# Output stage of an early-fusion embedding kernel in 23 groups of 384 tokens, and the last stores of three stages awaited one stage later

## The chip, the cores and the metric

The kernel runs on one core of a Trainium2 chip as one program. The metric is the device time of one execution in microseconds (us). A core has five engines with instruction queues of their own: PE (matrix multiply), DVE (vector), ACT (activation functions), POOL (GpSimd) and SP, which here only issues DMAs and waits. They meet through semaphores.

## The reference

A batch of B = 32 samples has 196 image tokens and 77 text tokens each, N = 273, so 32 x 273 = 8736 tokens of D = 192. Image patches of five shifted copies are normalised and embedded; text tokens run through one transformer layer; both are joined, and an attention block with 8-bit fake quantisation and a feed-forward block follow:

```python
h = concatenate([tok_ref(x, ...), txt_ref(x_txt, ...)], axis=1)
h = h + attn_ref(layernorm(h), w_qkv, b_qkv, w_proj, b_proj)
h = h + ffn_ref(layernorm(h), W1, b1, W2, b2, A1_W, A1_b, A2_W, A2_b, G_W, mids)
...
out = fake_quant(out) @ fake_quant(w_proj) + b_proj        # end of attn_ref
...
patch_out = _gelu(patch_tokens @ moe0_W1 + moe0_b1) @ moe0_W2 + moe0_b2
cls_out = ...   # the first six tokens of a sample: gated pairs of experts A1, A2
```

The output stage of the kernel computes the last line of `attn_ref` with its residual, the layer norm, and `patch_out` with its residual, for all tokens; the class stage then overwrites the first six tokens of each sample.

## The kernel before, in words

The program is a row of stages, each a function with its own block and its own tiles and semaphores: setup, image (`image_phase`), text (`text_phase`), scales, quantise, head scales, qkv, row, product, output (`output_phase`) and class (`class_phase`). Tensors pass from stage to stage in DRAM (`kept_H`, `kept_Y`, `kept_OT` in the profile) or in tiles of the dictionary C. At a block's end every engine drains its queue and meets the others at a barrier (rows with the block's own line: L254 image, L543 text, L1050 scales, L2095 output, L2504 class); then `Mem.clear` (L97 to L99) clears the stage's semaphores, and a second barrier follows. A store whose semaphore belongs to a stage must be awaited before that, and its tile is free for the next stage's use: so SP waits at the end of the image stage for the stores of h and y (L279, L280), of the text stage (L558, L559), and of the output stage (L2130, L2131). In the image stage POOL issues the stores itself; in the text and output stages SP does (L552, L557, L2125).

The output stage works on `GROUP_TOKENS` = 336 tokens at a time, 26 groups. A token group is laid out as GP = 112 partitions of 3 tokens for the element-wise work and as 336 columns for the matmuls that have tokens as moving columns. The steps of a group, with their lines: SP loads `ot` and `hin` (L2106 to L2108); ACT's `enlarge` (L2168) and DVE's `quantize` (L2351) round the attention output; PE's `project` (L2230, six matmuls); DVE's `norm` (L2365 residual, L2370 to L2376 statistics), POOL's power (L2139), DVE's `scale_norm` (L2384, y); PE's `turn` (L2240 and L2242, six transposes); ACT's `take_turned` (L2175, L2176) and DVE's `low_parts` (L2391, L2392) split the turned y into a high and a low half-precision part; PE's `fc1` for six blocks f of 128 hidden units (L2256, five matmuls of G moving columns each); ACT's `gelu` (L2188) and `high` (L2197) and DVE's `split` (L2398); PE's `fc2` (L2272, nine matmuls for each f, weights of GP columns, 192 moving columns; for f = 0 after three bias matmuls, L2265); DVE's `finish` (L2407); SP's store (L2125).

The order on PE is written by hand. One body, for a group and its neighbours:

```python
before(it, s, 4)                 # fc2 of the group before, f = 4
if exists(it, s, 1):
    project(it, s, 1)            # next group
fc1(it, s, 0)
before(it, s, 5)
fc1(it, s, 1)
fc1(it, s, 2)
fc1(it, s, 3)
fc2(it, s, 0)
fc1(it, s, 4)
fc1(it, s, 5)
fc2(it, s, 1)
fc2(it, s, 2)
if exists(it, s, 1):
    turn(it, s, 1)               # next group
fc2(it, s, 3)
```

`f0` means the five fc1 matmuls with f = 0, and so on. f0 waits for `low_parts` of its group; every fc1 waits for one of two PSUM banks, which gelu frees; the turn waits for y. Groups 0 and 1 are written out, 2 to 21 run as a loop of two bodies, 22 to 25 are written out again. SP loads four groups ahead, after a group's first 2 loads and the class stage's weights (`a1`, `a2`, `load_class_inputs` at L2000 to L2008) on the same queue.

Of the kernel before, what the change touches and what calls it, by code (L numbers as in the profile page):

```python
# [9 lines left out]
F32 = mybir.dt.float32  # L10
# [180 lines left out]
def image_phase(nc, T, C):  # L191
# [4 lines left out]
    with ExitStack() as ctx:  # L196
# [20 lines left out]
        h = m.sb("h", [128, TILES, D])  # L217
# [4 lines left out]
        y = m.sb("y", [128, TILES, D])  # L222
# [26 lines left out]
        h_stored = m.sem("h_stored")  # L249
        y_stored = m.sem("y_stored")  # L250
# [3 lines left out]
        with nc.Block() as block:  # L254

            @block.sync
            def _(sp):
# [21 lines left out]
                sp.wait_ge(h_stored, 16 * STEPS)  # L279
                sp.wait_ge(y_stored, 16 * STEPS)  # L280
# [172 lines left out]
def text_phase(nc, T, C):  # L453
# [6 lines left out]
    with ExitStack() as ctx:  # L460
# [41 lines left out]
        ho = m.sb("ho", [NTXT, TG, D])  # L502
        yo = m.sb("yo", [NTXT, TG, D])
# [34 lines left out]
        h_stored = m.sem("h_stored")  # L538
        y_stored = m.sem("y_stored")
# [3 lines left out]
        with nc.Block() as block:  # L543

            @block.sync
            def _(sp):
# [11 lines left out]
                sp.wait_ge(h_stored, 16 * B)  # L558
                sp.wait_ge(y_stored, 16 * B)  # L559
# [467 lines left out]
def scales(nc, T, C):  # L1027
# [4 lines left out]
    with ExitStack() as ctx:  # L1032
# [17 lines left out]
        with nc.Block() as block:  # L1050

            @block.sync
            def _(sp):
                sp.wait_ge(wint_ready, 1)
                sp.wait_ge(parts_ready, 1)
                sp.dma_start(wint[D2:D2 + 3, 1, :], parts[:, :, :].rearrange("o r n -> o (r n)")).then_inc(parts_placed, 16)
                sp.wait_ge(parts_placed, 16)

# [929 lines left out]
GROUP_TOKENS = 336  # L1988
GP = GROUP_TOKENS // 3
GROUPS = TOKENS // GROUP_TOKENS  # L1990
# [20 lines left out]
def output_phase(nc, T, C):  # L2011
# [3 lines left out]
    G = GROUP_TOKENS  # L2015
    FIRST, LAST = 1, (GROUPS - 4) // 2
    with ExitStack() as ctx:
# [19 lines left out]
        out = m.sb("out", [GP, 2, 3, D])  # L2037
# [36 lines left out]
        stored = [m.sem(f"stored{s}") for s in range(2)]  # L2074
        vchain = m.sem("vchain")

        def exists(it, s, k):

            return not isinstance(it, int) or 2 * it + s + k < GROUPS

# [4 lines left out]
        def steps(eng, body):  # L2085
# [5 lines left out]
            for it in range(LAST, GROUPS // 2):  # L2091
                for s in range(2):
                    body(it, s)

        with nc.Block() as block:  # L2095

            @block.sync
            def _(sp):

                def load(it, s, k):  # L2100

                    q, m = (s + k) % 2, it * 2 + (s + k)
                    if not (isinstance(m, int) and m < 2):
                        sp.wait_ge(big_done, m - 1)
                        sp.wait_ge(h2_done, m - 1)
                    sp.dma_start(ot[:, q, 0, :], T["OT"][0:128, bass.ts(m, G)]).then_inc(ot_loaded[q], 16)  # L2106
                    sp.dma_start(ot[0:D2, q, 1, :], T["OT"][128:D, bass.ts(m, G)]).then_inc(ot_loaded[q], 16)
                    sp.dma_start(hin[:, q, :, :].rearrange("p i d -> p (i d)"),  # L2108
                                 T["H"].rearrange("(r i) d -> r (i d)", i=3)[bass.ts(m, GP), :]).then_inc(hin_loaded[q], 16)
# [11 lines left out]
                def body(it, s):  # L2121
# [3 lines left out]
                    sp.dma_start(T["out"].rearrange("(r i) d -> r (i d)", i=3)[bass.ts(it * 2 + s, GP), :],  # L2125
# [3 lines left out]
                for s in range(2):  # L2129
                    sp.wait_ge(stored[s], 8 * GROUPS)  # L2130
                sp.wait_ge(C["experts_loaded"], 32)  # L2131
# [88 lines left out]
            def _(pe):  # L2220
# [87 lines left out]
                for f in (4, 5):  # L2308
                    fc2(GROUPS // 2 - 1, 1, f)

            @block.vector
            def _(v):
# [130 lines left out]
                for it in range(LAST, GROUPS // 2):  # L2443
                    for s in range(2):
                        body(it, s)
                split(GROUPS // 2 - 1, 1, 5)
                finish(GROUPS // 2 - 1, 1)


def class_phase(nc, T, C):  # L2450
# [5 lines left out]
    with ExitStack() as ctx:  # L2456
# [47 lines left out]
        with nc.Block() as block:  # L2504

            @block.sync
            def _(sp):
                sp.wait_ge(out_ready, 1)
                for a in range(A):
# [47 lines left out]
            def _(pe):  # L2557
                pe.wait_ge(loaded, 16 * NLOAD)
                pe.wait_ge(oq_ready, 1)
# [113 lines left out]
def attention_and_mlp(nc, T, C):  # L2673
    with ExitStack() as ctx:
# [8 lines left out]
        C["class_loaded"] = m.sem("class_loaded")  # L2683
        with ExitStack() as until_output:
# [13 lines left out]
        C["a2"] = m.sb("a2", [128, 5 * FT, D])  # L2698
        C["cl"] = {"b1": m.sb("class_b1", [128, 5 * FT]), "gw": m.sb("class_gw", [128, 2, 2 * NCLS]),
# [41 lines left out]
def program(nc, T):  # L2741

    with ExitStack() as ctx:
# [12 lines left out]
        C["tx_loaded"] = m.sem("tx_loaded")  # L2756
        C["wf"], C["wpf"], C["bqkv"] = m.sb("wf", [128, 2, 3 * D]), m.sb("wpf", [128, 2, D]), m.sb("bqkv", [1, 3 * D])
        C["wmx"] = m.sb("wmx", [128, 3])
        with ExitStack() as first:
# [5 lines left out]
                       "pos": text_sb("pos", [NTXT, D])}  # L2765
            C["idx"] = first.enter_context(nc.sbuf_tensor("c_idx", [NTXT, B], I32))
# [104 lines left out]
```

## Time and profile before

| | |
|---|---|
| Median of 3 runs | 1846.61 us (1846.56 to 1846.76) |
| The profiled execution | 1845.87 us, its span 1844.1 us |
| Mean granted clock of PE | 0.839 of full speed |
| Busy share of the span | PE 76%, DVE 77%, ACT 69%, POOL 26% |
| Output stage, from its first load's issue to its last store's issue | 1485.60 to 1788.4 us |

The profile's busy shares are means over stages with different limits: the row and product stages run in the middle of the span, where PE is granted half its clock; in the output stage it is granted all of it. What a change in the output stage is worth is read from that stage's own timeline: on PE, each row is a matmul with its start, and the distance between starts is what one costs. Of the boundaries between stages the rows of the sequencers tell (engine names with a q): a DRAIN or a wait that ends last there holds all five engines.

### The profile page before, as it was taken

The numbers are of one execution on the slowest core, as the hardware profiler recorded it, in microseconds if no ns is written. First come the engines' busy times: TensorE is split into PE (matmuls) and PEld (weight loads), VectorE is DVE, ScalarE is ACT, GpSimd is POOL, SyncE is SP. The second block draws the span as 40 slices with busy tenths as digits, with TensorE's granted clock in tenths as the row PEclk, the third lists the DMA queues.
The fourth block names the chain that finished last, engine by engine and source line by source line (L and its number), as shares of the span: only waits on it lengthen the run. The fifth ranks groups of instructions, "written<-read, shape, count | busy, mean of one in ns | idle before, by whom it ended". The sixth has DMA issues, their size and how long they took to land. (4 is left out here: it accounts for less than half of the span.)

```text
span 1844.1 us, 35921 instructions
## 1 busy us (share of the span) xinstructions
PE 1400.7 (76%) x10631; PEld 1047.7 (57%) x10631; DVE 1427.6 (77%) x3041; ACT 1264.1 (69%) x3048; POOL 471.2 (26%) x1051
## 2 busy tenths in 40 slices
PE   6999489999997377954444444449999949999977
PEld 5999378888886255721111111125555538888867
DVE  4788557776676487989999999989999947887861
ACT  1776344444443386979999999959999936777752
POOL 6211211111110000223333333326666700010100
PEclk9999789999999688975555555559999969999998
DMA  8877100000000033731011111013333362222210
GB/s 184 242 232 243 45 1 7 11 10 10 10 11 11 20 104 101 261 132 37 27 37 37 34 30 37 27 54 102 100 100 101 89 216 69 67 84 67 69 39 4
DMA packets 88777, 141.13 MB, mean 77 GB/s; under 512 B 12968, under 2 KB 70267, under 8 KB 88577
## 3 DMA queue, kind: packets, MB, share of 16 engines
q1 hardware_dynamic: 84545, 128.36, 24.1%
q0 software_dynamic: 3552, 11.53, 1.9%
q8 instruction: 40, 0.66, 0.1%
q10 hardware_dynamic: 608, 0.31, 0.1%
q14 instruction: 32, 0.26, 0.1%
HBM read 94.36 MB, written 45.80 MB: 76 GB/s over the span
## 5 line engine op out<-in xcount | busy, mean ns | idle before, releaser
L1513 PE MATMUL rw_ps<-rw_qk 32*128 32x273 bf16 x768 | 138.1, 404 | 222.5 <-DVE rw_sums L1545 139.1
L1579 ACT ACTIVATE rw_ps<-rw_ps,rw_nb 128x273 f32<-128x273 f32 x608 | 290.5, 523 | 15.6 <-POOL rw_nb L1480 14.3
L1538 DVE TENSOR_REDUCE rw_nm<-rw_ps 128x2 f32<-128x546 f32 x448 | 292.4, 698 | 11.0 <-PE rw_ps L1513 11.0
L1870 ACT ACTIVATE pr_e<-pr_ps 128x819 f32<-128x819 f32 x288 | 234.0, 854 | 31.1 <-PE pr_ps L1814 22.5
L1513 PEld LDWEIGHTS rw_ps<-rw_qk 32*128 32x128 bf16 x768 | 39.6, 99 | 320.7 <-DVE rw_sums L1545 154.2
L1946 DVE TENSOR_SCALAR pr_p<-pr_e 128x822 bf16<-128x822 f32 x288 | 178.2, 665 | 22.3 <-ACT pr_e L1870 12.8
L1579 ACT ACTIVATION_READ_ACCUMULATOR rw_ps<-rw_ps,rw_nb 128x1 f32 x608 | 163.7, 269 | 0.0
L1814 PE MATMUL pr_ps<-pr_q,raw_tiles 128*128 128x273 bf16 x864 | 151.4, 285 | 12.0 <-DMA pr_q<-kept_QK 11.5
L1480 POOL TENSOR_TENSOR rw_nb<-rw_nm,c_sc 128x2 f32<-128x2 f32 x448 | 86.1, 194 | 268.5 <-DVE rw_nm L1538 268.5
L377 PE MATMUL im_psx<-im_weff,im_xt 120*128 120x193 f32 x784 | 136.9, 334 | 0.7 <-DVE im_bias L400 0.7
L377 PEld LDWEIGHTS im_psx<-im_weff,im_xt 120*128 120x128 f32 x784 | 131.5, 194 | 1.0 <-DVE im_bias L400 1.0
L2272 PE MATMUL out_ps<-fin_w2h,out_hh 128*112 128x192 f16 x468 | 115.9, 248 | 8.7 <-DVE out_hl L2398 8.7
L2188 ACT ACTIVATE out_act_out<-out_ps,fin_b 128x336 f32<-128x336 f32 x156 | 83.0, 533 | 48.9 <-PE out_ps L2256 47.3
L2272 PE MATMUL out_ps<-fin_w2l,out_hh 128*112 128x192 f16 x468 | 115.8, 247 | 0.0
L2272 PE MATMUL out_ps<-fin_w2h,out_hl 128*112 128x192 f16 x468 | 115.8, 247 | 0.0
L1577 ACT ACTIVATE rw_ps<-rw_ps,rw_nb 128x273 f32<-128x273 f32 x256 | 113.6, 511 | 0.0
L1814 PEld LDWEIGHTS pr_ps<-pr_q,raw_tiles 128*128 128x128 bf16 x864 | 70.5, 98 | 63.6 <-issue 21.2
L1833 PE MATMUL pr_ps<-pr_p,raw_tiles 128*128 128x273 bf16 x576 | 100.9, 284 | 6.3 <-POOL raw_tiles L141 2.9
L1545 DVE TENSOR_REDUCE rw_sums<-rw_ps 128x2 f32<-128x546 f32 x128 | 93.0, 727 | 14.9 <-ACT rw_ps L1577 14.6
L141 POOL TENSOR_TENSOR raw_tiles<-pr_vt,c_one 32x48 bf16<-32x48 bf16 (+1 forms) x192 | 98.5, 513 | 18.9 <-POOL raw_tiles L141 6.2
L2398 DVE SCALAR_TENSOR_TENSOR out_hl<-out_act_out,c_sc,out_hh 128x336 f16<-128x336 f32 x156 | 83.8, 564 | 17.1 <-ACT out_hh L2197 16.3
L2139 POOL TENSOR_TENSOR out_rstd<-out_var,c_nhalf 112x3 f32<-112x3 f32 x26 | 28.9, 1110 | 263.1 <-DVE out_var L2376 263.1
(407 smaller groups left out, 3579.4 us busy)
## 6 DMA issues: line engine op xcount, KB each, us to landing
im_xt<-in_xcol SPq DMA_DIRECT2D x49, 480.0 KB, 5.7
kept_QK<-qk_qko SPq DMA_DIRECT2D x64, 205.5 KB, 2.0
rw_qk<-kept_QK SPq DMA_DIRECT2D x32, 411.0 KB
raw_tiles<-kept_QK SPq DMA_DIRECT2D x128, 51.4 KB, 1.8
pr_q<-kept_QK SPq DMA_DIRECT2D x32, 205.5 KB, 2.6
qz_yt<-kept_Y SPq DMA_DIRECT2D x32, 204.8 KB
out_hin<-kept_H SPq DMA_DIRECT2D x26, 252.0 KB, 3.2
out<-out_out SPq DMA_DIRECT2D x26, 252.0 KB, 3.1
```

The source lines that it names most:

```text
L141: return pool.tensor_tensor(out, src, one.to_broadcast(list(src.shape)), ALU.mult)
L377: last = pe.matmul(psx[s][:, 0:D + 1], xt[:, s, k, :], weff[:, k, :], start=(k == 0), stop=(k == KT - 1))
L1513: ins = pe.matmul(ps[:, bank + c, 0:N], qk[r, s, 0, g, t * 128:(t + 1) * 128], qk[r, s, 1, g, 0:N], start=True, stop=True)
L1538: v.tensor_reduce(nm[:, s, columns(pair)], ps[:, bank:bank + w, 0:N], AX.X, ALU.max, negate=True).then_inc(maxed, 1)
L1545: v.tensor_reduce(zz[s][:, columns(PAIRS[u])], ps[:, bank_u:bank_u + 2, 0:N], AX.X, ALU.add).then_inc(summed[(n - LATER) % 4], 1)
L1577: ins = act.activation(scores, scores, ACT.Exp, bias=nb[:, s, i:i + 1], scale=alpha)
L1579: ins = act.activation(scores, scores, ACT.Exp, bias=nb[:, s, i:i + 1], scale=alpha, accum_out=zz[s][:, i:i + 1])
L1814: ins = pe.matmul(out, keys, q[:, s, g, 0:N], start=True, stop=True)
L1833: ins = pe.matmul(ps[:, 6, 0:N], v, probs, start=(n == 0), stop=(n == 3 * A_LAST + 2))
L1870: act.activation(e[:, w % 3, :, 0:N], ps[:, 3 * at:3 * at + 3, 0:N], ACT.Exp, scale=alpha).then_inc(exp_done[at], 1)
L1946: v.tensor_scalar(p[:, at, :, :].rearrange("p c n -> p (c n)"), e[:, at, :, :].rearrange("p c n -> p (c n)"), ROUND, ROUND, ALU.add, ALU.s ...
L2272: ins = pe.matmul(place(6, i), h[:, f, at], C[w][:, f, :], start=False, stop=(f == FT - 1 and part == 2), skip_group_check=True)
```

## The change

The output stage now takes 384 tokens at a time, GP = 128, in 23 groups. Since 23 x 384 = 8832 is 96 more than there are, the last group takes the last 384 tokens, 96 of which the group before has computed too; SP awaits that group's store before it stores the last. Groups 0 and 1 and 18 to 22 are written out, 2 to 17 run in the loop.

```diff
-GROUP_TOKENS = 336
+GROUP_TOKENS = 384
...
-GROUPS = TOKENS // GROUP_TOKENS
+GROUPS = -(-TOKENS // GROUP_TOKENS)
...
+    END = GROUPS - 1
...
+        def rows_of(m, size):
+
+            if isinstance(m, int) and m == GROUPS - 1:
+                return slice(TOKENS // (G // size) - size, TOKENS // (G // size))
+            return bass.ts(m, size)
+
...
-            for it in range(LAST, GROUPS // 2):
+            for it in range(LAST, END // 2 + 1):
...
-                    body(it, s)
+                    if it * 2 + s <= END:
+                        body(it, s)
...
-                    sp.dma_start(T["out"].rearrange("(r i) d -> r (i d)", i=3)[bass.ts(it * 2 + s, GP), :],
+                    if isinstance(it, int) and it * 2 + s == END:
+                        sp.wait_ge(stored[1 - s], 16 * ((END + 1) // 2))
+                    sp.dma_start(T["out"].rearrange("(r i) d -> r (i d)", i=3)[rows_of(it * 2 + s, GP), :],
...
-                    fc2(GROUPS // 2 - 1, 1, f)
+                    fc2(END // 2, END % 2, f)
```

The loads use `rows_of` in the place of `bass.ts` as the store does, and DVE's last split and finish take END as PE's last fc2 does. The stored tiles move out of the stages into C, so that they stay untouched while the next stage runs, with semaphores that outlive the stage. The waits for these stores move: image to the end of SP's text stage, text to the end of SP's scales stage, output to the class stage, ahead of the stores that overwrite class rows. The wait for the class experts' weights moves from SP's output stage to PE's class stage.

```diff
-        h = m.sb("h", [128, TILES, D])
+        h, y = C["image_h"], C["image_y"]
...
-        y = m.sb("y", [128, TILES, D])
...
-        h_stored = m.sem("h_stored")
-        y_stored = m.sem("y_stored")
+        h_stored, y_stored = C["image_stored"]
...
-                sp.wait_ge(h_stored, 16 * STEPS)
-                sp.wait_ge(y_stored, 16 * STEPS)
...
-        ho = m.sb("ho", [NTXT, TG, D])
-        yo = m.sb("yo", [NTXT, TG, D])
+        ho, yo = C["text_h"], C["text_y"]
...
-        h_stored = m.sem("h_stored")
-        y_stored = m.sem("y_stored")
+        h_stored, y_stored = C["text_stored"]
...
-                sp.wait_ge(h_stored, 16 * B)
-                sp.wait_ge(y_stored, 16 * B)
+                for stored in C["image_stored"]:
+                    sp.wait_ge(stored, 16 * STEPS)
...
+                for stored in C["text_stored"]:
+                    sp.wait_ge(stored, 16 * B)
```

```diff
-        out = m.sb("out", [GP, 2, 3, D])
+        out = C["output"]
...
-        stored = [m.sem(f"stored{s}") for s in range(2)]
+        stored = C["output_stored"]
...
-                for s in range(2):
-                    sp.wait_ge(stored[s], 8 * GROUPS)
-                sp.wait_ge(C["experts_loaded"], 32)
...
+                for s in range(2):
+                    sp.wait_ge(C["output_stored"][s], 16 * ((GROUPS - s + 1) // 2))
...
+                pe.wait_ge(C["experts_loaded"], 32)
...
+        C["output_stored"] = [m.sem(f"output_stored{s}") for s in range(2)]
...
+        C["output"] = m.sb("output", [GP, 2, 3, D])
...
+        C["text_h"], C["text_y"] = m.sb("text_h", [NTXT, TG, D]), m.sb("text_y", [NTXT, TG, D])
+        C["image_stored"] = m.sem("image_h_stored"), m.sem("image_y_stored")
+        C["text_stored"] = m.sem("text_h_stored"), m.sem("text_y_stored")
...
+            C["image_h"] = first.enter_context(nc.sbuf_tensor("c_image_h", [128, TILES, D], F32))
+            C["image_y"] = first.enter_context(nc.sbuf_tensor("c_image_y", [128, TILES, D], F32))
```

On PE nothing changes place within a group. These are project, f0 and the start of the following fc2 at one place of the output stage, first of before, then of the change (the last numbers are partitions or weight columns by moving columns; fin_ and c_ are tiles of C, out_ tiles of the stage):

```order
L2230 MATMUL out_ps<-c_wpint,out_oq 112x192 x6
L2256 MATMUL out_ps<-out_yh,fin_w1h 128x336
L2256 MATMUL out_ps<-out_yl,fin_w1h 128x336
L2256 MATMUL out_ps<-out_yh,fin_w1h 128x336
L2256 MATMUL out_ps<-out_yh,fin_w1l 128x336 x2
L2272 MATMUL out_ps<-fin_w2h,out_hh 112x192
L2272 MATMUL out_ps<-fin_w2h,out_hl 112x192
L2272 MATMUL out_ps<-fin_w2l,out_hh 112x192
```

```order
L2233 MATMUL out_ps<-c_wpint,out_oq 128x192 x6
L2259 MATMUL out_ps<-out_yh,fin_w1h 128x384
L2259 MATMUL out_ps<-out_yl,fin_w1h 128x384
L2259 MATMUL out_ps<-out_yh,fin_w1h 128x384
L2259 MATMUL out_ps<-out_yh,fin_w1l 128x384 x2
L2275 MATMUL out_ps<-fin_w2h,out_hh 128x192
L2275 MATMUL out_ps<-fin_w2h,out_hl 128x192
L2275 MATMUL out_ps<-fin_w2l,out_hh 128x192
```

Project and fc2 have 128 output rows where they had 112, with the same 192 columns; fc1 has 384 columns where it had 336; the number of instructions in a group is the same.

On SP, the end of the text stage and the whole scales stage (L1056 or L1050 is its small store), with the waits; a semaphore is printed by the first name under which the program has used it, and the branch at a block's end carries the waits ahead of it:

```order
L557 DMA kept_Y<-tx_yo 77x192 [waits im_multiplied3]
L557 DMA kept_Y<-tx_yo 77x192 x3
L547 REGISTER_ALU
L547 COMPARE_AND_BRANCH
L543 UNCONDITIONAL_BRANCH [waits im_multiplied5,im_multiplied4]
L1052 UNCONDITIONAL_BRANCH [waits barrier_Pool_Activation_PE_DVE_SP_release]
L1056 DMA c_wint<-qs_parts 3x1x576 [waits im_nmr_done,im_wsh_loaded7]
L1050 UNCONDITIONAL_BRANCH [waits im_x_loaded0]
```

```order
L551 DMA kept_Y<-c_text_y 77x192 [waits im_multiplied3]
L551 DMA kept_Y<-c_text_y 77x192 x3
L541 REGISTER_ALU
L541 COMPARE_AND_BRANCH
L537 UNCONDITIONAL_BRANCH [waits c_image_y_stored,c_image_h_stored]
L1046 UNCONDITIONAL_BRANCH [waits barrier_Pool_Activation_PE_DVE_SP_release]
L1050 DMA c_wint<-qs_parts 3x1x576 [waits im_x_loaded1,im_x_loaded0]
L1044 UNCONDITIONAL_BRANCH [waits c_text_y_stored,c_text_h_stored,im_x_loaded2]
```

The text stage's end awaits the image stores instead of its own, and the scales stage's end awaits the text stores behind its own small one. The end of the image stage (L254, now L252) has no wait left.

On SP again, from the end of the output stage's loop to the end of the class stage:

```order
L2088 REGISTER_ALU
L2088 COMPARE_AND_BRANCH
L2125 DMA out<-out_out 112x576 [waits im_multiplied5] x4
L2095 UNCONDITIONAL_BRANCH [waits se_loaded,im_ones_set,im_multiplied6]
L2506 UNCONDITIONAL_BRANCH [waits barrier_Pool_Activation_PE_DVE_SP_release]
L2511 DMA out<-cl_out 32x192 [waits im_taken2]
L2511 DMA out<-cl_out 32x192 x5
L2504 UNCONDITIONAL_BRANCH [waits im_taken3]
```

```order
L2131 DMA out<-fin_output 128x576 [waits im_ones_set] x4
L2131 DMA out<-fin_output 128x576 [waits im_wsh_loaded3,im_ones_set]
L2099 UNCONDITIONAL_BRANCH
L2510 UNCONDITIONAL_BRANCH [waits barrier_Pool_Activation_PE_DVE_SP_release]
L2517 DMA out<-cl_out 32x192 [waits im_wsh_loaded3,im_wsh_loaded2,im_taken4]
L2517 DMA out<-cl_out 32x192 x5
L2508 UNCONDITIONAL_BRANCH [waits im_taken5]
```

The branch at the output stage's end has no wait left; the last group's store has a second one (the store of the group before), and the first of the class stage's stores now carries three.

## Rows read from the trace of the kernel before

**Rows 1.** Table of stretches: window, its length, engines' busy time, PEclk, DMA share, GB/s

```profile
1485.00:1507.00 22.00, 9.89 (x42) 6.38 (x43) 13.03 (x50) 7.13 (x12) 0.92 (x2) 0.50 0.92 320
...
1580.00:1640.00 60.00, 59.88 (x568) 50.01 (x568) 48.98 (x141) 43.43 (x93) 6.76 (x6) 1.00 0.27 77
```

**Rows 2.** PE timeline (start, duration, engine, line): first fc1, groups 1 and 25

```profile
1524.09 0.31 PE L2256 MATMUL out_ps<-out_yh,fin_w1h 128*128 128x336 f16 x1
...
1777.44 0.32 PE L2256 MATMUL out_ps<-out_yh,fin_w1h 128*128 128x336 f16 x1 [0.44 <-DVE out_yh L2392]
```

**Rows 3.** PE timeline of one body: f0, fc2, f1, f3, turn, fc2, next f0

```profile
1640.43 0.31 PE L2256 MATMUL out_ps<-out_yh,fin_w1h 128*128 128x336 f16 x1
...
1641.15 0.25 PE L2272 MATMUL out_ps<-fin_w2h,out_hh 128*112 128x192 f16 x1
...
1641.90 0.31 PE L2256 MATMUL out_ps<-out_yh,fin_w1h 128*128 128x336 f16 x1
...
1643.49 0.32 PE L2256 MATMUL out_ps<-out_yh,fin_w1h 128*128 128x336 f16 x1
...
1648.03 0.25 PE L2272 MATMUL out_ps<-fin_w2l,out_hh 128*112 128x192 f16 x1
...
1648.26 0.32 PE L2240 MATMUL out_ps<-c_ident,out_y 112*128 112x112 f32 x1
...
1648.89 0.25 PE L2272 MATMUL out_ps<-fin_w2h,out_hh 128*112 128x192 f16 x1
...
1651.06 0.31 PE L2256 MATMUL out_ps<-out_yh,fin_w1h 128*128 128x336 f16 x1
```

**Rows 4.** Timeline of DVE and ACT in the same body

```profile
1642.19 0.94 DVE L2407 SCALAR_TENSOR_TENSOR out_out<-out_ps,c_sc,out_h 112x384 f32<-112x384 f32 x2 [1.29 <-PE out_ps L2272]
1647.24 0.96 DVE L2384 TENSOR_SCALAR out_y<-out_h,out_mv,out_rstd 112x192 f32<-112x192 f32 x3 [0.33 <-POOL out_rstd L2139]
...
1649.09 0.45 ACT L2175 ACTIVATE out_yh<-out_ps 128x336 f16<-128x336 f32 x1 [1.23 <-PE out_ps L2242]
...
1650.42 0.50 DVE L2392 TENSOR_TENSOR out_yh<-out_ps,out_yh 64x336 f16<-64x336 f32 x1
```

**Rows 5.** PE timeline of the qkv stage: matmuls with 128-column weights

```profile
743.33 0.49 PE L1403 MATMUL qk_ps<-c_wint,c_YT 128*128 128x192 bf16 x4
743.66 0.33 PE L1403 MATMUL qk_ps<-c_wint,qk_yL 128*128 128x192 bf16 x2
```

**Rows 6.** Groups of instructions by line and shape, output and class stages

```profile
L2272 PEld LDWEIGHTS out_ps<-fin_w2h,out_hh 128*112 128x112 f16 x468 | 61.3, 131 | 11.3 <-DVE out_hl L2398 8.9
...
L2256 PEld LDWEIGHTS out_ps<-out_yh,fin_w1h 128*128 128x128 f16 x312 | 30.8, 99 | 24.0 <-ACT out_act_out L2188 7.5 <-issue 4.2 <-DVE out_yh L2392 1.9
...
L2365 DVE SCALAR_TENSOR_TENSOR out_h<-out_ps,c_sc,out_hin 112x384 f32<-112x384 f32 x26 | 15.9, 612 | 0.0
...
L2365 DVE SCALAR_TENSOR_TENSOR out_h<-out_ps,c_sc,out_hin 112x192 f32<-112x192 f32 x26 | 10.6, 408 | 0.0
...
L2188 ACT ACTIVATE out_act_out<-out_ps,fin_b 128x336 f32<-128x336 f32 x156 | 83.0, 533 | 48.9 <-PE out_ps L2256 47.3
...
L2552 ACT ACTIVATE cl_hid<-cl_ps,fin_class_b 128x96 f32<-128x96 f32 x12 | 3.4, 336 | 1.8 <-PE cl_ps L2592 1.8
```

**Rows 7.** ACT timeline: the wait for group 2's input, early in the output stage

```profile
1517.41 1.36 ACT L2168 ACTIVATE out_big<-out_ot,out_rounding 128x336 f32<-128x336 f32 x2 [9.42 <-DMA out_ot<-kept_OT]
```

**Rows 8.** Sequencer rows of L254: engine, operation, count, ns (min/median/max), start

```profile
L254 POOLq DRAIN  x1: 5073/5073/5073, 200.9 to 200.9; - x1
...
L254 DVEq DRAIN  x1: 17/17/17, 202.4 to 202.4; - x1
```

**Rows 9.** SP's waits, whole span: waited for, us in total, times, longest

```profile
SPq L280 <- DMA kept_Y<-im_y: 33.3, 1, 33.3
...
SPq L2131 <- DMA out<-out_out: 2.1, 1, 2.1
...
SPq L559 <- DMA kept_Y<-tx_yo: 1.2, 1, 1.2
```

More of the change, by code:

```diff
@@ L2105, in load @@
                         sp.wait_ge(h2_done, m - 1)
-                    sp.dma_start(ot[:, q, 0, :], T["OT"][0:128, bass.ts(m, G)]).then_inc(ot_loaded[q], 16)
-                    sp.dma_start(ot[0:D2, q, 1, :], T["OT"][128:D, bass.ts(m, G)]).then_inc(ot_loaded[q], 16)
+                    sp.dma_start(ot[:, q, 0, :], T["OT"][0:128, rows_of(m, G)]).then_inc(ot_loaded[q], 16)
+                    sp.dma_start(ot[0:D2, q, 1, :], T["OT"][128:D, rows_of(m, G)]).then_inc(ot_loaded[q], 16)
                     sp.dma_start(hin[:, q, :, :].rearrange("p i d -> p (i d)"),
-                                 T["H"].rearrange("(r i) d -> r (i d)", i=3)[bass.ts(m, GP), :]).then_inc(hin_loaded[q], 16)
+                                 T["H"].rearrange("(r i) d -> r (i d)", i=3)[rows_of(m, GP), :]).then_inc(hin_loaded[q], 16)
                 sp.wait_ge(const_set, 1)
@@ L2442, in _ @@
                 chain.end(LAST - FIRST)
-                for it in range(LAST, GROUPS // 2):
+                for it in range(LAST, END // 2 + 1):
                     for s in range(2):
-                        body(it, s)
-                split(GROUPS // 2 - 1, 1, 5)
-                finish(GROUPS // 2 - 1, 1)
+                        if it * 2 + s <= END:
+                            body(it, s)
+                split(END // 2, END % 2, 5)
+                finish(END // 2, END % 2)
 def class_phase(nc, T, C):
```

## The prediction

> **What bounds the kernel now.** I read the profile's time slices first, to see that the change touches the last fifth of the span (the output stage) and three stage boundaries; then the table of stretches; then PE's timeline through one group of the output stage; then DVE and ACT in the same microseconds; then SP's waits and the sequencer rows at a boundary.
>
> In the steady stretch PE counts as busy 59.88 of 60 us at a granted clock of 1.00, which is the 2.4 GHz level [rows 1]. That is not PE at its peak, since a matmul's end is modelled. The starts tell more. From the first matmul of group 1 to the first of group 25 there are 24 periods in 1777.44 - 1524.09 = 253.35 us [rows 2], so 10.556 us for 336 tokens. Inside one body [rows 3] five fc1 matmuls take 0.72 us (0.144 each, 336 moving columns) and nine fc2 matmuls 0.75 us (0.083 each, 192 moving columns). PE stops at three points: ahead of f3 (f1 to f3 is 1643.49 - 1641.90 = 1.59, of which 1.44 is work: 0.15 idle, waiting for a PSUM bank), ahead of the transposes (the last fc2 begins at 1648.03, the turn at 1648.26: 0.15 idle), and ahead of the next f0 (from the turn to 1651.06 are 2.80 us, of which the turn takes 0.63, 18 fc2 matmuls 1.50 and six project matmuls of the same 192 columns 0.50: 0.17 idle).
>
> These stops are closed by a ring through other engines [rows 4]: fc2 of the last f ends, DVE finishes the group from 1642.19, normalises the next, has y ready at 1647.24 + 0.96 = 1648.20; PE turns it at 1648.26; ACT copies it from 1649.09; then DVE's two subtractions follow, the second from 1650.42 to 1650.92, and f0 follows at 1651.06. So a group costs a ring of fixed steps with some column-dependent ones in it, and the question is how much of 10.556 us grows when 336 becomes 384.
>
> **The change, part by part.** The sum is made against the profiled execution, 1845.87 us, which lies 0.74 us under the median of the runs shown, 1846.61 us.
>
> *Fewer, larger groups.* 23 groups instead of 26, so 21 periods instead of 24 between the first matmuls of group 1 and of the last group. Per period:
>
> - fc1 grows by columns: 0.72 x 48/336 = 0.10 us per set of five, six sets between f0 and the turn, +0.62 us.
> - fc2, project and the bias rows keep their count and 192 moving columns, so +0, if a 128-column weight hides as the 112-column one does. The nearest row is a matmul with 128-column bf16 weights and 192 moving columns in the qkv stage: four of them from 743.33 to 743.66, 0.083 us each, as fc2 has [rows 5]. I take 0. Weight loads themselves are listed at 131 ns for 112 columns and 99 ns for 128 columns [rows 6], so the wider one is not the longer one here.
> - The wait ahead of the turn goes: PE arrives 0.62 later, y only 0.10 (f0) + 0.05 (one split of DVE on the path) later. -0.15. The bank wait ahead of f3 shrinks by about 0.06, since PE gets there 0.10 later per set and gelu grows by 0.04. What is late next is PE itself.
> - From the turn to the next f0, now 2.80 us: six transposes take 0.63 [rows 3] and grow by 128/112, +0.09. ACT's two copies: gelu rows of 336 and 96 columns take 533 and 336 ns, 0.82 ns a column [rows 6], so +0.04 each. DVE's two subtractions: 612 and 408 ns at 384 and 192 columns, 1.06 ns a column [rows 6], +0.05 each. Together +0.27, all on the path, because f0 already waits for them. The cover that hides most of this stretch, the 2.63 us of PE work above, grows by the transposes' 0.09 alone, so the idle time ahead of f0 becomes 0.17 + 0.18 = 0.35.
> - Partition count (112 to 128) costs DVE, ACT and POOL rows nothing I can see a reason for: the columns per partition of finish, norm and y are unchanged. They lie on the ring only behind PE now.
>
> Sum 0.62 - 0.15 - 0.06 + 0.27 = 0.68 us for this body; ACT's second copy starts before the first ends (1649.09 + 0.45), so I take 0.64: a period of 11.2 us. Bounds: 11.0 if only fc1 grows and both waits go wholly (0.62 - 0.30 + 0.1), 11.45 if no wait shrinks (0.62 + 0.27). 21 x 11.2 = 235.2 against 253.35: **-18.2 us** (-22.4 to -12.9).
>
> *Start.* In the body of group 0, ACT waits 9.42 us for group 2's load, until 1517.41 [rows 7], in a stretch where the DMA engines are 0.92 busy at 320 GB/s [rows 1]. The loads of groups 0 to 2 are a seventh larger, by 3 x 2 x 192 x 48 x 4 bytes = 0.22 MB, 0.7 us at that rate; the wider operations of the first group hide in part behind that wait. **+0.8** (0 to 1.5).
>
> *Tail.* The last group has six fc1 sets and no successor: **+0.6**. Its rows overlap the group before by 96 tokens, work that the 23 equal groups already count, and its store waits for that group's store, issued a period earlier, long landed: 0, or with nothing behind it on SP's queue at most the 2.1 us that SP waits for such a landing now [rows 9].
>
> *Image to text boundary.* SP no longer waits for the stores of h and y. But POOL holds the barrier: it issues the last store of y itself, and the DRAIN on its queue at the block's end begins at 200.9 and takes 5.073 us [rows 8], to 205.97. The barrier can't open before that, whatever SP does. POOL's instructions don't change. I take **0**; if the drain vanished, at most DVE's own arrival at 202.4 [rows 8] would set it, -3.5.
>
> *Text to scales boundary.* SP waits 1.2 us for the last store of y [rows 9] as the last of the engines: **-1.2**. The same wait, moved into SP's scales stage, stands behind that stage's own small store, issued later than either: 0.
>
> *Output to class boundary.* SP waits 2.1 us for the last store [rows 9], again last: **-2.0**, keeping 0.1 for the larger drain. The moved waits stand ahead of SP's final stores and of PE's expert matmuls; both were met long before: **+0.1** for the extra instructions.
>
> Sum: -18.2 + 0.8 + 0.6 - 1.2 - 2.0 + 0.1 = -19.9. From 1845.87 that is 1826.0; carried to the median, 1826.7, rounded to **1826.5 us**.
>
> A rule that speaks against this: the Trainium skill, "TensorE: Matmul & The Clock Gate", section "LDWEIGHTS (loading the stationary operand)", gives a load's time as its columns divided by 1.2 per ns, so 93 ns at 112 and 107 ns at 128. By an estimate from that page the 63 loads of a group with fewer than 128 columns would cost up to 0.84 us more if none were hidden, and the sum would be near -2. The trace disagrees (131 against 99 ns) [rows 6]. The same page, section "Weight-path perf modes — Fast Weight Load (FWL) and DoubleRow", says that the faster loading is on at exactly 128 columns of a type other than FP32; with that the rows agree.
>
> **The rivals.**
>
> 1. *A group's ring grows as its tokens.* Then the period is 10.556 x 384/336 = 12.06, 21 of them 253.3 us, and only the boundaries are left: 0.8 + 0.6 - 3.2 + 0.1 = -1.7, 1844.9 us, within the same. For it: fc1, gelu, splits and transposes are column work. Against: fc2 (54 of some 100 matmuls), norm, POOL and finish aren't.
> 2. *The image boundary shrinks too.* -3.5 more, 1823 us. It needs POOL's drain to be something other than a wait for its own store. For it: SP waited 33.3 us in all for that store [rows 9] and was let go by it. Against: the 5.073 us row. The Trainium skill, "Perfetto Trace Analysis", section "DMA Instruction — SWDGE (GPSIMD)", puts the profiled end of a GpSimd DMA at the end of descriptor generation; by that alone POOL would be free at once and the boundary would shrink, while the DRAIN row says it isn't.
> 3. *Slower: fc2 becomes bound by its weight loads.* If loads of 128 columns no longer hid under 192 moving columns, the pitch of fc2, project and bias matmuls would be a load's own time. At the 99 ns row [rows 6] the 63 matmuls of a group cost 63 x 0.016 = 1.0 us more, a period of 12.2, 21 us back: 1848 us; at 0.131 us, 63 x 0.048 = 3.0, 14.2, 1890 us. It decides from a pitch of 0.101 us on. For it: each matmul has its own load, none is reused. Against: [rows 5, 6], and that today's 131 ns loads hide under 83 ns.
>
> **How the numbers follow.** What a measurement here can tell from no change is about 0.2%, 3.7 us. Chances: the forecast 0.85, rival 2 0.07, rival 1 0.05, rival 3 0.03. The range takes in a period of 11.0 to 11.45 us and most of rival 2: the sum with 11.0 is -24.1 (1822.5), with 11.45 it is -14.6 (1832); with rival 2 the low end is 1821. Rivals 1 and 3 lie outside, 8 in 100. Faster by over 0.2% is 0.95, within it 0.03, slower 0.02.
>
> **What would show it.** In the profile after: 21 periods of some 11.2 us from the second group's f0 to the last's; five fc1 in 0.82 us, nine fc2 still in 0.75; no idle ahead of the transposes, about 0.35 us ahead of f0 with DVE's subtraction as releaser; SP's waits at the text and output block ends gone, DVE or ACT the last to arrive; POOL's drain of 5 us at the image block's end unchanged. A pitch of fc2 above 0.09 would prove rival 3, a period above 11.6 would sink the sum, and a text stage that begins 3.5 us earlier would be rival 2.

## The result and the profile after

The changed kernel ran in 1822.55 us (median of 4 runs, 1820.82 to 1826.0), the kernel before in 1846.59 us (median of 4, 1845.16 to 1846.76): a ratio of 0.9874, 95% interval 0.9857 to 0.9891. The profiled execution is 1821.93 us with a span of 1820.2 us, 23.9 us under that of before. 1822.55 lies in the range, 4 us under the predicted 1826.5.

The first and the last period of the output stage, on PE's timeline (start, duration, engine, line), answer to [rows 2]:

```profile
1521.15 0.33 PE L2259 MATMUL out_ps<-out_yh,fin_w1h 128*128 128x384 f16 x1
...
1755.28 0.34 PE L2259 MATMUL out_ps<-out_yh,fin_w1h 128*128 128x384 f16 x1 [0.62 <-DVE out_yh L2395]
```

21 periods in 1755.28 - 1521.15 = 234.13 us, 11.15 us each. One body of PE's timeline, from the turn over the next f0 to f3 and the turn after it, answers to [rows 3]:

```profile
1641.04 0.27 PE L2243 MATMUL out_ps<-c_ident,out_y 128*128 128x128 f32 x1
...
1641.69 0.25 PE L2275 MATMUL out_ps<-fin_w2h,out_hh 128*128 128x192 f16 x1
...
1643.18 0.66 PE L2233 MATMUL out_ps<-c_wpint,out_oq 128*128 128x192 bf16 x6
...
1644.04 0.33 PE L2259 MATMUL out_ps<-out_yh,fin_w1h 128*128 128x384 f16 x1 [0.20 <-DVE out_yh L2395]
...
1644.86 0.25 PE L2275 MATMUL out_ps<-fin_w2h,out_hh 128*128 128x192 f16 x1
...
1645.60 0.33 PE L2259 MATMUL out_ps<-out_yh,fin_w1h 128*128 128x384 f16 x1
...
1647.34 0.34 PE L2259 MATMUL out_ps<-out_yh,fin_w1h 128*128 128x384 f16 x1
...
1652.17 0.25 PE L2275 MATMUL out_ps<-fin_w2l,out_hh 128*128 128x192 f16 x1
...
1652.26 0.27 PE L2243 MATMUL out_ps<-c_ident,out_y 128*128 128x128 f32 x1
```

Five fc1 matmuls of 384 columns take 1644.86 - 1644.04 = 0.82 us, the nine fc2 matmuls behind them 0.74, as before: their weights are wider and their pitch is the same. The last fc2 before the turn begins at 1652.17 and the turn 0.09 us later, with no idle time left. Project ends its issue at 1643.18 + 6 x 0.083 = 1643.68, and f0 waits until 1644.04: 0.36 us, which DVE's second subtraction ends. The other engines in the same stretch show the ring from the turn through ACT and DVE back to f0, as [rows 4] did (first DVE's y, then ACT's two copies, then DVE's two subtractions):

```profile
1639.83 0.96 DVE L2387 TENSOR_SCALAR out_y<-out_h,out_mv,out_rstd 128x192 f32<-128x192 f32 x3 [0.29 <-POOL out_rstd L2142]
```

```profile
1641.89 0.49 ACT L2178 ACTIVATE out_yh<-out_ps 128x384 f16<-128x384 f32 x1 [1.03 <-PE out_ps L2245]
1642.28 0.47 ACT L2179 ACTIVATE out_yh<-out_ps 64x384 f16<-64x384 f32 x1
```

```profile
1642.79 0.56 DVE L2394 TENSOR_TENSOR out_yl<-out_ps,out_yh 128x384 f16<-128x384 f32 x1 [0.47 <-ACT out_yh L2179]
1643.36 0.55 DVE L2395 TENSOR_TENSOR out_yh<-out_ps,out_yh 64x384 f16<-64x384 f32 x1
```

y is ready at 1640.79, 0.25 us ahead of the turn. ACT copies from 1641.89; DVE's first subtraction begins at 1642.79, behind ACT's second copy, which it does not read; the second ends at 1643.91.

The weight loads of the groups of fc2 (last numbers: busy us, mean ns of one), against 131 ns in [rows 6]:

```profile
L2275 PEld LDWEIGHTS out_ps<-fin_w2h,out_hh 128*128 128x128 f16 x414 | 40.8, 98 | 11.4 <-DVE out_hl L2401 8.5
```

The boundaries. The sequencer rows of the image block's end (L252 now, as [rows 8]) and what is left of SP's waits at the three places (as [rows 9]):

```profile
L252 POOLq DRAIN  x1: 5089/5089/5089, 200.0 to 200.0; - x1
...
L252 DVEq DRAIN  x1: 17/17/17, 201.6 to 201.6; - x1
```

```profile
SPq L252 <- PEq L252: 35.6, 1, 35.6
...
SPq L2130 <- DMA out<-fin_output: 1.7, 1, 1.7
...
SPq L2514 <- DMA out<-fin_output: 0.8, 1, 0.8
...
SPq L2099 <- PEq L2099: 0.2, 1, 0.2
...
SPq L537 <- PEq L537: 0.2, 1, 0.2
```

SP arrives at the image barrier 35.6 us early and gains nothing, because POOL's DRAIN takes 5.089 us as it did. From ACT's last normalisation to the clearing of the stage's semaphores (POOL's row L98) the traces show 5.73 us before and 5.74 after. At the text and output ends SP's waits for stores are gone; 0.2 us of barrier is left. From DVE's last drain to L98 it was 1.92 us at the text stage's end and is 0.71, and 2.77 at the output stage's end and is 0.67. In the class stage the store of the last group shows as 0.8 us of waiting on SP (L2514), ahead of its 45.7 us wait for the class results, so it costs nothing. The new wait ahead of the last group's store (L2130) is 1.7 us long, from 1758.34 to 1760.08; DVE finishes that group only at 1766.78, so it costs nothing either.

The span cut into stages (us from one L98 row of POOL to the next; a stage's barrier is in it). Left out are setup, scales, head scales, qkv and row, together 503.7 us before and in the change:

| | image | text | quantise | product | output | class | span |
|---|---|---|---|---|---|---|---|
| before | 201.44 | 426.30 | 78.09 | 275.85 | 307.16 | 51.49 | 1844.06 |
| the change | 200.60 | 425.64 | 77.72 | 275.19 | 286.08 | 51.26 | 1820.16 |
| the change again | 200.74 | 425.27 | 78.00 | 275.72 | 286.48 | 51.31 | 1820.80 |
| waits alone | 200.33 | 425.42 | 77.54 | 275.53 | 304.92 | 50.68 | 1838.64 |
| groups alone | 200.14 | 424.93 | 78.11 | 275.68 | 288.13 | 50.77 | 1821.44 |

21.1 of the 23.9 us lie in the output stage. The image stage's 0.8 us and what the quantise, product and class stages differ by are of the size by which executions of the same code differ (next section).

On PE's clock the rows say more than the description of the profile before does. In that profile PE's granted clock is 0.50 (the 1.2 GHz level) in the row stage, but in the product stage only until about 1235 us, and 1.00 (the 2.4 GHz level) from 1300 to 1480. In the output stage it is 1.00 in the steady stretch, but 0.50 in the first 22 us [rows 1].

### The profile page after: what moved, and what is told of

Read it like the earlier page. It is cut to its first block and busy times, and to the rows that moved or that the text cites. A ratio compares the mean times of both kernels' runs of the same rounds, so it can differ in the third digit from the quotient of the medians.

```text
span 1820.2 us, 34988 instructions
## 1 busy us (share of the span) xinstructions
PE 1375.7 (76%) x10334; PEld 1015.3 (56%) x10334; DVE 1411.6 (78%) x2969; ACT 1257.6 (69%) x3000; POOL 469.9 (26%) x1048
## 5 line engine op out<-in xcount | busy, mean ns | idle before, releaser
L2191 ACT ACTIVATE out_act_out<-out_ps,fin_b 128x384 f32<-128x384 f32 x138 | 79.0, 573 | 45.6 <-PE out_ps L2259 44.1
L2275 PE MATMUL out_ps<-fin_w2h,out_hh 128*128 128x192 f16 x414 | 102.6, 248 | 8.2 <-DVE out_hl L2401 8.2
L2275 PE MATMUL out_ps<-fin_w2h,out_hl 128*128 128x192 f16 x414 | 102.6, 248 | 0.0
L2275 PE MATMUL out_ps<-fin_w2l,out_hh 128*128 128x192 f16 x414 | 102.5, 248 | 0.0
L2259 PE MATMUL out_ps<-out_yh,fin_w1h 128*128 128x384 f16 x276 | 91.3, 331 | 5.5 <-DVE out_yh L2395 5.0
L2401 DVE SCALAR_TENSOR_TENSOR out_hl<-out_act_out,c_sc,out_hh 128x384 f16<-128x384 f32 x138 | 81.0, 614 | 16.1 <-ACT out_hh L2200 15.4
```

The lines of the kernel that those rows point to most:

```text
L2275: ins = pe.matmul(place(6, i), h[:, f, at], C[w][:, f, :], start=False, stop=(f == FT - 1 and part == 2), skip_group_check=True)
```

## The experiments

**The two halves of the change apart.** One kernel takes only the new group size, with the stores awaited in their own stages; the other only the moved waits and homes, by the changed kernel's code with one line undone:

```diff
-GROUP_TOKENS = 384
+GROUP_TOKENS = 336
```

The groups alone:

> Only the 23 groups of 384 tokens; the last stores are awaited in their own stages as before. My theory (a group's period is fixed work plus what its columns add): period 11.15 us as in the changed kernel, 21 of them, output stage about 19 us shorter than before, SP's waits at the ends of text and output stage back at 1.2 and 2.1 us; about 1846.6 - 19.5 = 1827 us. Rival (the boundaries carry more than their 3.2 us, for instance because the moved homes change other stages too): 1829 to 1831 us, with the image, quantise and product stages as long as before.

Measured 1826.03 us (4 runs), ratio 0.9902 (0.9887 to 0.9917). That is the theory's time, and under the rival's 1829 us. 21 periods of 11.16 us, output stage 288.13 us, and SP's waits of 1.2 us for the text stage's store and 1.7 us for the output stage's are back. The waits alone:

> Only the moved waits and homes; 26 groups of 336 tokens as before. My theory: period 10.56 us unchanged, text to scales boundary -1.2 us, output to class boundary -2.0 us, image to text boundary 0 because POOL's drain of 5.1 us still holds it; 1843.4 us. Rival (the image boundary shrinks too): -6.7 us, 1839.9 us. Rival (the moved waits only move the waiting): 1846.6 us, with SP's waits of 1 to 2 us found in the scales and class stages.

Measured 1841.12 us (11 runs), ratio 0.9975 (0.9966 to 0.9984), so -3.0 to -6.3 us by the interval against its own runs of before (1845.19), the forecast -3.2 at its upper end. By the ratios the two halves add up to -22.7 us, and the whole change is -23.3. The trace shows where: periods of 10.55 us as before, 0.72 us from DVE's last drain to L98 at the text end (1.92 before) and 0.66 at the output end (2.77 before), together -3.3; and from ACT's last normalisation to the text stage 5.73 us, unchanged. The first rival is out by that row. The second is out too: the moved and added waits show as 0.9 us in the class stage, ahead of a wait of 44.8 us, and as 2.1 us that end 5.9 us ahead of the last group's result. What the times show beyond -3.3, about 1 us, the boundaries do not explain.

**The change once more**, to see how far untouched stages scatter.

> The changed kernel once more, on the same chip as the next three, to see how far stages that nothing touches differ between executions. Theory (the part of the 23.9 us between the two profiles that lies in image, quantise and product work is scatter): those stages differ from the changed kernel's first profile by up to 1 us either way, while the output stage's 21 periods come out at 234.1 us again. Rival (the moved tiles make those stages shorter): they come out as in the first profile, some 2 us under the kernel before together.

Measured 1822.75 us (4 runs), ratio 0.9879 (0.9862 to 0.9895). The table above has its stages: product 0.5 us longer than in the first profile, text 0.4 shorter, the 21 periods 234.12 us again. Over all ten experiments, none of which touches its work, the product stage lies between 275.06 and 276.35 us and the quantise stage between 77.30 and 78.11. In image, quantise and product together the change lies 1.87 us and, once more, 0.92 us under the kernel before; but the groups alone, whose tiles are where they were, lie 1.45 us under it. So no share of the gain is put down to the moved tiles. One doubt is left: in the quantise stage the two kernels with unmoved tiles are the longest of all twelve (78.09 and 78.11 us, the others 77.30 to 78.00), and no run settles whether up to half a microsecond there belongs to the moved tiles.

**What holds the image boundary.** SP, idle there, issues the stage's last store of y instead of POOL, with a semaphore of its own:

```diff
                 load_text_weights(sp, T, C)
+                sp.wait_ge(y_done, STEPS)
+                sp.dma_start(T["Y"].rearrange(...)[:, bass.ds((STEPS - 1) * (TILES * IPT), TILES * IPT), :]
+                             .rearrange(...), y[:, :, :].rearrange(...)).then_inc(C["last_y_stored"], 16)
...
-                store("Y", y, STEPS - 1, y_done, y_stored)
```

> The changed kernel, but the image stage's very last store of y is issued by SP instead of POOL. My theory (POOL's drain waits for POOL's own stores to land, and that alone holds the image to text barrier): the drain now ends some 1.9 us after the landing of the last h store, before DVE arrives; the text stage begins about 3.5 us earlier after the last normalisation, 1819 us. Rival (the barrier is held by the store itself, whoever issues it): no gain, 1822.5 us.

Measured 1820.99 us (4 runs), ratio 0.9869 (0.9854 to 0.9884). By the times alone that is not told apart from the change. The trace tells it (sequencer rows of the block's end):

```profile
L252 POOLq DRAIN  x1: 6332/6332/6332, 197.5 to 197.5; - x1
...
L252 DVEq DRAIN  x1: 17/17/17, 204.1 to 204.1; - x1
```

The drain's row begins at 197.5, 1.1 us ahead of the row of POOL's last store, now that of h (198.62), and ends at 203.85, ahead of DVE's 204.1; from the last normalisation to L98 it is now 2.24 us instead of 5.74, the 3.5 us that were expected. The rival is out: the store of y that SP issues lands at 205.61, behind L98 at 204.31, so the barrier did not wait for it. In this execution the image stage's work itself ran some 2.5 us later than in the change, which hides the gain in the total. Over all profiles it shows: the image stage takes 197.47 to 199.59 us in the three kernels with this edit (two follow below), 200.14 to 203.57 in the nine without.

That a drain of POOL lasts until its own last store has landed fits both: 203.14 landed and 205.08 ended in the change, 201.95 and 203.85 here, 1.9 us apart each time. What is not shown is whether the landing itself ends it: from the start of the store's row to its landing are 3.3 us in all twelve kernels, so a drain that ends 5.2 us after that start would look the same.

**How the period depends on the tokens.** The same code with 288 tokens a group, 31 groups:

```diff
-GROUP_TOKENS = 384
+GROUP_TOKENS = 288
```

> The changed kernel with 288 tokens a group: 31 groups, 29 periods. My theory (most of the period does not depend on columns, and below 336 the ring through DVE and POOL sets a floor): period 10.2 us (10.0 to 10.3), with PE waiting about 0.5 us ahead of the turn; 29 x 10.2 = 296 us against 253, about 1884 us. Rival (the period goes with the tokens): 10.556 x 288/336 = 9.05 us, 262 us, about 1851 us.

Measured 1878.79 us (one run), 5 us under the 1884 and far from the rival's 1851. On PE's timeline, the first and the last f0, and one turn with the fc2 ahead of it:

```profile
1521.79 0.29 PE L2259 MATMUL out_ps<-out_yh,fin_w1h 128*128 128x288 f16 x1
...
1650.23 0.25 PE L2275 MATMUL out_ps<-fin_w2l,out_hh 128*96 128x192 f16 x1
...
1650.56 0.30 PE L2243 MATMUL out_ps<-c_ident,out_y 96*128 96x96 f32 x1
...
1814.27 0.30 PE L2259 MATMUL out_ps<-out_yh,fin_w1h 128*128 128x288 f16 x1 [0.26 <-DVE out_yh L2395]
```

29 periods in 292.48 us, 10.09 each. Three sizes now stand beside each other: 288, 336 and 384 tokens cost 10.09, 10.56 and 11.15 us, so 48 tokens cost 0.47 and 0.59 us where a cost by tokens would ask for 1.5. PE waits 0.25 us ahead of the turn, half of what was expected, and y ends just before it: y is late for small groups, PE for large ones.

**What is idle in the new period.** ACT signals its two copies apart, so that DVE's first subtraction waits for the first alone:

```diff
-                    act.activation(yh[:, q, 0, :], ps[:, 2, 0:G], ACT.Copy)
+                    act.activation(yh[:, q, 0, :], ps[:, 2, 0:G], ACT.Copy).then_inc(high_ready, 1)
...
-                    v.wait_ge(high_ready, it * 2 + (s + k + 1))
+                    v.wait_ge(high_ready, it * 4 + (2 * (s + k) + 1))
                     v.tensor_tensor(yl[:, q, :], ps[:, 2, 0:G], yh[:, q, 0, :], ALU.subtract)
+                    v.wait_ge(high_ready, it * 4 + (2 * (s + k) + 2))
```

> The changed kernel, but ACT signals each of its two copies of the turned y apart, so DVE's first subtraction need not wait for the second copy. Theory (PE's 0.36 us of idle time ahead of f0 is the ring through ACT and DVE): the second subtraction ends 0.37 us earlier, f0 follows project at once, period 11.15 - 0.36 = 10.8 us, 21 x 0.36 = 7.5 us, about 1815 us. Rival (PE's own work sets the period, the idle time would turn up ahead of the turn or of f3): period 11.1 us, 1822 us.

Measured 1814.72 us (4 runs), ratio 0.9834 (0.9818 to 0.9851). The end of the ring, on DVE and on PE:

```profile
1643.32 0.56 DVE L2394 TENSOR_TENSOR out_yl<-out_ps,out_yh 128x384 f16<-128x384 f32 x1
1643.89 0.55 DVE L2396 TENSOR_TENSOR out_yh<-out_ps,out_yh 64x384 f16<-64x384 f32 x1
```

```profile
1644.09 0.66 PE L2233 MATMUL out_ps<-c_wpint,out_oq 128*128 128x192 bf16 x6
1644.58 0.33 PE L2259 MATMUL out_ps<-out_yh,fin_w1h 128*128 128x384 f16 x1
```

f0 follows project's six issues (1644.09 + 0.49) at once; 21 periods take 1752.65 - 1524.89 = 227.76 us, 10.85 each: 0.30 us less, of the 0.36 that were expected. The idle time ahead of f0 was the ring's, and behind it PE's own work is the bound: 30 fc1 matmuls at 0.164 us, 63 of 192 columns at 0.083 and the turn's 0.65 make 10.80 us.

**The turn earlier.** The six transposes go ahead of the last three fc2 matmuls of f = 2:

```diff
-                    fc2(it, s, 2)
-                    if exists(it, s, 1):
-                        turn(it, s, 1)
+                    fc2(it, s, 2, (lambda: turn(it, s, 1)) if exists(it, s, 1) else None)
```

> The changed kernel, but the six transposes go ahead of the last three fc2 matmuls of f = 2 instead of behind them. Theory (y is ready 0.25 us before the turn now, and the ring from the turn to f0 sets f0): the turn starts about 0.2 us earlier, the idle time ahead of f0 shrinks by as much, period 10.95 us, about 4 us less, 1818.5 us. Rival (y is the one that is late, as before the change): PE waits ahead of the turn instead, period unchanged, 1822.5 us.

Measured 1819.79 us (4 runs), ratio 0.9862 (0.9845 to 0.9878). Periods of 11.04 us, half of the expected saving. The turn starts as soon as y is there:

```profile
1640.93 0.96 DVE L2387 TENSOR_SCALAR out_y<-out_h,out_mv,out_rstd 128x192 f32<-128x192 f32 x3 [0.29 <-POOL out_rstd L2142]
```

```profile
1641.82 0.25 PE L2277 MATMUL out_ps<-fin_w2l,out_hh 128*128 128x192 f16 x1
1641.94 0.33 PE L2243 MATMUL out_ps<-c_ident,out_y 128*128 128x128 f32 x1
```

y ends at 1641.89, 7.88 us behind its f0 at 1634.01, where it was 1640.79 - 1632.91 = 7.88 in the change: the turn can come no earlier than that, and the ring from there to f0 is 1645.00 - 1641.94 = 3.06 us, 0.06 longer than the change's 3.00.

**The stage's start.** Groups 2 and 3 are loaded ahead of the class experts' weights, and these one expert at a time in groups 18 to 21:

```diff
-                for k in range(2):
+                for k in range(4):
                     load(0, 0, k)
...
-                sp.dma_start(C["a1"][:, :, :], T["a1"]).then_inc(C["experts_loaded"], 16)
...
-                load_class_inputs(sp, T, C)
-                for k in range(2, 4):
-                    load(0, 0, k)
...
+                late = {18: [0], 19: [1, 2], 20: [3], 21: [4]}
...
+                    if isinstance(it, int) and it * 2 + s in late:
+                        for e in late[it * 2 + s]:
+                            load_expert(e)
+                        if it * 2 + s == 18:
+                            load_class_inputs(sp, T, C)
```

> The changed kernel, but the loads of groups 2 and 3 go ahead of the class experts' weights, and these and the class inputs are loaded during groups 18 to 21, one expert at a time. Theory (the first body's wait of 8.84 us on ACT is group 2's load, held on SP's queue behind the experts' weights): the wait goes, the first fc1 of groups 0 and 1 lie 13 to 15 us apart instead of 21.6, 6 to 8 us less, about 1815.5 us; nothing is late in the class stage. Rival (the stage's start is bound by the clock and the DMA engines anyway): at most 2 us less.

Measured 1813.46 us (4 runs), ratio 0.983 (0.9813 to 0.9846). The first f0 of groups 0 and 1:

```profile
1497.69 0.50 PE L2265 MATMUL out_ps<-out_yh,fin_w1h 128*128 128x384 f16 x1 [1.15 <-DVE out_yh L2401]
...
1510.21 0.34 PE L2265 MATMUL out_ps<-out_yh,fin_w1h 128*128 128x384 f16 x1
```

12.52 us apart instead of 21.6, more than was expected; ACT no longer waits for a load there, and the class stage is 50.97 us, as long as ever. Mainly two things make up the 9.1 us. In the change PE stands still between the turn of group 1 and the first fc2 matmul behind it, 8.4 us longer than here. And by then its granted clock has fallen to 0.50 (the last row is of the kind of [rows 1], the clock its third number from the end):

```profile
1517.86 0.34 PE L2275 MATMUL out_ps<-fin_w2h,out_hh 128*128 128x192 f16 x1 [8.20 <-DVE out_hl L2401]
```

```profile
1517.80:1520.60 2.80, 2.74 (x18) 2.59 (x19) 2.64 (x5) 1.49 (x4) 0.00 (x0) 0.50 0.04 9
```

So 18 fc2 matmuls take 2.79 us in the change (1517.86 to 1520.65), and 1.48 us here (1507.94 to 1509.42) at a clock of 1.00: 1.3 us are the clock's. The experiment moves the experts' weights and the class inputs together, so it does not tell them apart. In the change's trace the first class input's issue, right behind the weights, lasts from 1487.52 to 1504.27 on SP, and the 16 others up to group 2's load 7.5 us in all.

**Three together**, as a version that beats both kernels:

> The changed kernel with three of the edits above together: last y stored by SP, ACT's two copies signalled apart, group loads ahead of the experts' weights. Theory (the three lie in different places and add): image boundary -3.5, 21 periods of 10.85 instead of 11.15 us -6.4, start -9.1; 1822.6 - 19.0 = 1803.6 us. Rival (they meet: a faster period makes the late loads of the experts collide with the last groups' loads): periods of the last five groups longer than 10.85 us, 1806 us or more.

Measured 1801.69 us (5 runs), ratio 0.976 (0.9747 to 0.9773), 2.4% under the kernel before. Image boundary 2.24 us, 21 periods of 10.81 us up to the last with none among the last five longer than in the loop, first two f0 11.37 us apart. With the turn earlier as well:

> The same with the turn ahead of the last three fc2 matmuls of f = 2 as well. Theory (with the copies signalled apart PE's own work sets the period, 10.85 us): no gain from the turn, or a small loss because PE then waits for y; 1803 to 1806 us. Rival (the ring still sets f0): another 0.1 us a period, 1801.5 us.

Measured 1801.49 us (4 runs), ratio 0.9763 (0.9748 to 0.9778): the same in time. Its periods are 10.88 us, 0.07 longer, as expected where PE's work is the bound, and its output stage is 2.2 us longer in the profile; that its time is no longer goes with an image stage 0.8 us and a product stage 1.3 us shorter, within the scatter of these stages.

## Why the prediction came out as it did, step by step

- **The period.** Forecast 11.2, measured 11.15, so -19.2 us in place of -18.2; the mechanism was right, and the growth was 0.59 us where 0.64 was taken. Its parts: from f0 to the turn 8.22 us in the body shown (worked out as 8.24); the wait ahead of the turn gone, that ahead of f3 down from 0.15 to 0.10; the idle time ahead of f0 0.36 where 0.35 was worked out. Mis-sized was the turn itself: 0.09 us longer was expected, and the rows show 1641.69 - 1641.04 = 0.65 against 0.63, so from the turn to f0 it is 3.00 us, 0.20 longer where 0.27 was worked out. The transposes' pitch did grow, from 0.095 to 0.11 us, but in [rows 3] the turn had begun behind a wait, and its first transpose took 0.15.
- **The start.** This step failed. +0.8 us was taken for larger loads; the first f0 of group 1 came 39.9 us behind the last drain of the stage before (SP's), 40.2 in the kernel before. The 0.3 us are within scatter: in the change once more it is 40.3, in the kernel of the waits alone, with the smaller loads, 40.2. So the runs show about 0 in place of +0.8. The larger loads lie in time that the stage loses to something else: the first f0 of group 0 did come later behind that drain (18.3 us against 17.4, and 17.7 in the waits alone), but ACT's wait for group 2's load shrank from 9.42 to 8.84 us. That load waits on SP's queue behind the class experts' weights and inputs, and moving these gave 9 us.
- **The tail.** +0.6 forecast; from the last f0 to DVE's last drain 11.56 us against 11.02: +0.5.
- **The boundaries.** Image 0, text -1.2, output -2.1, all as forecast (0, -1.2, -2.0). The kernel of the waits alone shows them without the groups. The added waits, taken at +0.1, cost nothing that shows.
- **The sum.** -19.2 - 0.3 + 0.5 - 1.2 - 2.1 = -22.3 us, against 23.9 between the two profiles, 24.0 between the medians and 22.3 by the ratio of the repeat (1846.59 x 0.0121). The rest, 1.6 us and in the repeat nothing, lies in the image, text, quantise, product and class stages and is of the size of their scatter; no step of the prediction accounts for it. Of the 4 us by which the time came out under the forecast, about half are the period and the start; most of the other half is luck of the executions.
- **The rivals.** A period by tokens would be 12.06 us; 11.15 and the 288-token kernel exclude it. The image boundary did not shrink, and POOL's DRAIN is why: taken off the last store, it let the boundary go 3.5 us earlier. The row of that store's DMA is 0.54 us long and ends 2.76 us ahead of the landing; the queue's drain behind it lasted until 1.9 us after the landing. The Trainium skill, "Perfetto Trace Analysis", section "DMA Instruction — SWDGE (GPSIMD)", puts the profiled end of such a DMA at the end of descriptor generation; the DMA's own row agrees, as it ends ahead of the landing. Weight loads did not bind: 0.082 us a matmul, 98 to 99 ns a load. In the traces the loads of 128 columns are shorter than those of 112 columns, 99 against 131 ns. The Trainium skill, "TensorE: Matmul & The Clock Gate", section "LDWEIGHTS (loading the stationary operand)", gives columns over 1.2, by which they would be longer; the trace disagrees. The same page of the Trainium skill, section "Weight-path perf modes — Fast Weight Load (FWL) and DoubleRow", has the faster loading on at exactly 128 columns of a type other than FP32; the trace agrees.

## What to carry to other kernels

Price a larger tile by the stage's own ring: list each step once with its column-dependent part, and see which waits vanish when one engine comes later; here a seventh more tokens cost 6% more time. A wait moved to the next stage is worth only what the last engine at the barrier waits, so look for who else arrives late (POOL's drain hid one of three moved waits whole). A wait for a load early in a stage can cost more than its length, if PE's granted clock falls during it (8.4 us of waiting and 1.3 us of slower matmuls here). And look at the idle time that is left after the change: one signal for two copies cost 0.3 us in each of 21 periods.

## What the runs showed of the hardware

- Weight loads of 128 columns in half precision are listed at 98 to 99 ns, of 112 columns at 131 ns and of 96 columns (288 tokens) at 124 ns; with 192 moving columns the matmul pitch was 0.083 us with each, so the shorter load gains nothing here.
- POOL's DRAIN at a block's end lasted until about 1.9 us after its last store had landed (landing 203.14, end 205.08; with POOL's last store another one, 201.95 and 203.85), while SP's drain beside its own unfinished store took 0.12 us at the output stage's end.
- After PE had stood still for 8.2 us at the start of the output stage, its granted clock was 0.50 for the next 18 fc2 matmuls, which then took 2.79 us instead of 1.48.
- The image stage took 200.60 us in the change and 203.57 with ACT's copies signalled apart, whose edit lies in the output stage; such scatter is more than a boundary is worth here, so the boundaries were read from rows, not from times.
